# Whole projection groups at even steps, head outputs mostly at odd steps, in an adaLN transformer block

## The diff under test

A group of the projection, 6 matmuls, is issued whole behind the scores of an even step; before, 3 matmuls came at the odd step ahead of it and 3 at the even step. The scheduler of the head outputs counts 6 matmuls of other work at each even step (in the last pair up to step 22), which puts most outputs at odd steps. The waits for the weights' low parts move with the groups.

```diff
@@ y_schedule
         other = {t: 2 for t in range(STEPS) if t % QT in (CSTEP, CSTEP + 1) or t == T_AT}
+        groups = STEPS - QT if last else STEPS
+        other.update({t: YM + other.get(t, 0) for t in range(0, groups, 2)})
         if not last:
             other.update({t: 3 + other.get(t, 0) for t in range(STEPS - QT - 1, STEPS)})
-        elif phase:
-            other.update({t: 2 + other.get(t, 0) for t in range(YSUM[1] + 2, STEPS - QT - 1)})
         done = {t0 - 1: 0}
@@ TensorE, pair
                     run_scores(t, j % 2, t % 2)
-                    if not (first and t == 0) and not (last and ahead >= UNITS):
-                        if ahead >= UNITS and at == half == 0:
+                    if half and not (first and t == 0) and not (last and ahead >= UNITS):
+                        if at == 0 and ahead in (1, UNITS):
 
-                            pe.wait_ge(wqk_lo, p * 2 + 3 + (ahead - UNITS))
-                        if first and ahead == 2 and at == half == 0:
+                            pe.wait_ge(wqk_lo, p * 2 + (2 if ahead == 1 else 3))
+                        if first and ahead == 2 and at == 0:
 
                             pe.wait_ge(hT_lo, NB * DC)
-                        run_proj(p * (4 * UNITS) + 4 * ahead + at, ahead % UNITS, ORDER[at], half)
+                        for part in range(2):
+                            run_proj(p * (4 * UNITS) + 4 * ahead + at, ahead % UNITS, ORDER[at], part)
```

## The program it belongs to

```python
qkv = jnp.einsum('bsh,hf->bsf', h, w_qkv).reshape(b, s, 3, 16, 128)
scores = jnp.einsum('bhqd,bhkd->bhqk', q, k) / jnp.sqrt(jnp.float32(128))
probs = jax.nn.softmax(scores, axis=-1)
values = jnp.einsum('bhqk,bhkd->bhkd', probs, v)
out = jnp.einsum('bsf,fh->bsh', values, w_o)
x = x + ga * out
```

## Where the time went without the edit

| | before |
|---|---|
| time, median of 3 runs | 889.26 us (888.70 to 889.32) |
| profiled execution, its own time | 889.26 us |
| span of the profiled execution | 887.4 us |
| granted TensorE clock | 1.00 |
| TensorE busy | 867.2 us (98%) |
| VectorE busy | 771.6 us (87%) |
| ScalarE busy | 685.7 us (77%) |
| GpSimd busy | 561.6 us (63%) |
| TensorE waiting for ScalarE's exponential before scores | 0.5 us |

### Profiler output for the unedited kernel

The page is one execution under the profiler, slowest core; times in us unless marked ns, Lnnn a source line. Parts: engine busy times, 40 slices in busy tenths (PEclk is TensorE's granted clock), DMA queues, the critical chain, the costliest instruction groups (busy, mean ns, idle before and its releaser), DMA issues.

```text
span 887.4 us, 14019 instructions
## 1 busy us (share of the span) xinstructions
PE 867.2 (98%) x4138; PEld 717.8 (81%) x4138; DVE 771.6 (87%) x1013; ACT 685.7 (77%) x1663; POOL 561.6 (63%) x476
## 2 busy tenths in 40 slices
PE   5999999999999999999999999999999999999998
PEld 4888788887888888887888888888888787778887
DVE  6799888989898988998899889988999999987755
ACT  3788888887888888888888888978888888843332
POOL 4956956685577658675758575856676584863222
PEclk9999999999999999999999999999999999999999
DMA  9110001000100010000100010001000000000001
GB/s 276 30 57 1 1 0 48 1 1 1 36 12 0 1 36 12 0 0 4 45 0 0 1 47 0 0 1 46 2 0 1 1 0 1 1 1 13 18 19 48
DMA packets 18584, 16.99 MB, mean 19 GB/s; under 512 B 3552, under 2 KB 17760, under 8 KB 18528
## 3 DMA queue, kind: packets, MB, share of 16 engines
q1 hardware_dynamic: 18528, 16.40, 6.1%
HBM read 14.30 MB, written 2.10 MB: 18 GB/s over the span
## 4 chain that ended last, share of the span: by engine, by line
PE 79%; DVE 10%; issue 5%; ACT 4%; POOL 1%; DMA 0%; ACTq 0%; SPq 0%; DVEq 0%; POOLq 0%
PE score L893 33%; PE proj L863 16%; PE ybank L908 15%; DVE psumw L1255 4%; PE misc L930 3%; PE score L803 2%; ACT prob L745 2%; PE score L804 2%; PE score L805 2%; DVE nmax L1244 1%; DVE praw L1166 1%; PE ybank L805 1%; PE ybank L804 1%; PE ybank L803 1%; ACT ysc L658 1%
## 5 line engine op out<-in xcount | busy, mean ns | idle before, releaser
L893 PE MATMUL score<-qk 128*128 128x512 f32 x1536 | 401.0, 396 | 1.1 <-ACT prob L745 0.5
L1244 DVE TENSOR_REDUCE nmax<-score 128x1 f32<-128x1024 f32 x256 | 311.3, 1216 | 73.3 <-PE score L893 70.2
L893 PEld LDWEIGHTS score<-qk 128*128 128x128 f32 x1536 | 280.5, 188 | 60.0 <-ACT prob L745 5.4
L745 ACT ACTIVATE prob<-score,nmax 128x1024 f32<-128x1024 f32 x256 | 284.0, 1110 | 49.5 <-DVE nmax L1244 48.8
L450 POOL TENSOR_TENSOR qk<-praw,qk 128x512 fp32r<-128x512 f32 x124 | 200.2, 1614 | 190.2 <-ACT qk L627 190.2
L1255 DVE SCALAR_TENSOR_TENSOR psumw<-prob,rz,psumw 128x1024 f32<-128x1024 f32 x224 | 317.2, 1416 | 0.2
L463 POOL TENSOR_TENSOR attn<-attn,ysc 128x256 f32<-128x256 f32 x240 | 236.3, 988 | 49.6 <-ACT ysc L658 40.1
L624 ACT ACTIVATE praw<-proj 128x512 f32<-128x512 f32 x126 | 75.4, 599 | 57.2 <-PE proj L863 56.4
L658 ACT ACTIVATE ysc<-ybank,colsum 128x256 f32<-128x256 f32 x240 | 99.4, 468 | 11.1 <-POOL attn L463 9.9
L863 PE MATMUL proj<-hTh,wqkh 128*128 128x512 f32 x252 | 99.5, 395 | 1.4 <-DVE hTl L1183 1.4
L908 PE MATMUL ybank<-mvoh,hTh 128*128 128x512 f32 x248 | 97.4, 393 | 1.9 <-ACT ysc L658 1.9
(11 more groups left out here) (184 smaller groups left out, 1042.1 us busy)
## 6 DMA issues: line engine op xcount, KB each, us to landing
wraw<-in_L_attn_w_qkv SPq DMA_DIRECT2D x24, 256.0 KB, 2.9
woraw<-in_L_attn_w_o SPq DMA_DIRECT2D x8, 256.0 KB, 2.7
out<-attn SPq DMA_DIRECT2D x16, 128.0 KB, 1.7
x<-in_L_attn_x SPq DMA_DIRECT2D x3, 512.0 KB, 7.6
wdraw<-in_L_ffn_wq_down SPq DMA_DIRECT2D x1, 704.0 KB, 4.4
attn<-in_L_ffn_wq_gate SPq DMA_DIRECT2D x1, 640.0 KB, 8.6
attn<-in_L_ffn_wq_up SPq DMA_DIRECT2D x1, 640.0 KB, 6.0
prob<-in_L_wmod SPq DMA_DIRECT2D x1, 512.0 KB, 4.1
```

The costliest lines, as they stand in the source:

```text
L745: nc.scalar.activation(prob[:, t % 4, :], score[t % 2][:, :, :], ACT.Exp, bias=nmax[:, t % 4:t % 4 + 1], scale=1.0, accum_out=zsum[:, t % ...
L893: last = nc.tensor.matmul(score[buf][:, h, :], st[:, tile], mov[:, h * BANK:(h + 1) * BANK], start=n == 0, stop=n == 2)
L1244: nc.vector.tensor_reduce(nmax[:, t % 4:t % 4 + 1], score[t % 2][:, :, :], AX.XY, ALU.max, negate=True).then_inc(max_done, 1)
```

## Forecast, written ahead of the run

TensorE sets the pace with unchanged matmuls, so only its small waits count: net 0.2 to 0.3 us a pair times 7 pairs, 1.4 to 2 us more. Predicted 890.6 us, range 886.5 to 894.0.

## On the chip

The kernel now needs 1.6% more time.

| | before | after |
|---|---|---|
| time, median | 889.15 us (888.70 to 889.32, 4 runs) | 903.57 us (902.51 to 903.76, 4 runs) |
| ratio after / before | | 1.0159 (95%: 1.0147 to 1.0171) |
| span of the profiled execution | 887.4 us | 900.7 us |
| TensorE busy | 867.2 us | 877.3 us |
| VectorE, ScalarE busy | 771.6, 685.7 us | 771.2, 684.6 us |

The change costs 14.4 us. No engine has more work (TensorE's larger busy time holds short waits, as the windows show) and the clock is the same. First the answer to the earlier trace rows: windows of the changed kernel, columns as there.

What follows compares the result with a forecast made beforehand.

Steps and rivals of the forecast that it cites:

- The direction: Whole kernel: slower by over 0.2% had 0.39, within 0.2% 0.37, faster by over 0.2% 0.24.
- the mechanism with its places: Even steps: later projection end delays ScalarE's copy, then exponential; scores wait about 0.2 us after steps 30/31 and 18/19.
- The term of the start of a pair: Pair start: ScalarE's chain fixed, one matmul fewer behind step 31's scores; 0.2 us more, including the wait after step 30.
- 0.2 at steps 18 and 19: Steps 18 and 19: two outputs and a transpose group give TensorE 3.61 us against 3.81; about 0.2 us wait.
- a wait of 0.25 us for a bank: Step 21: the output waits about 0.25 us for a free bank, but an equal wait there falls away.
- a little at step 9: Step 9: banks' turn is late, so somewhat more than 0.2 us a pair; 0.2 to 0.3 us net.
- 1.36 + 0.04 + 2.41 = 3.81 us: Even steps: earliest start of scores two steps on, after the even step's scores end; before it was 3.13 us.
- The way to the other side: Pairs: whole outputs at odd steps give VectorE an even beat, shrinking waits; 0.4 us less a pair would end at 886.4 us.
- The rival: From the experiments, not the prediction: uneven steps on TensorE cost by themselves; no chance given.

## Looking back

### Why the prediction was wrong

The prediction was 890.6 us, 886.5 to 894.0; measured were 903.57 us, a loss of 14.4 us where about 1.5 was forecast. In what follows a step is one of the 32 of a pair of heads, and TensorE's leftover is the time between starts of its instructions beyond their usual widths, mean of pairs 1 to 6.

**The main cause.** Issued whole at the even step, a projection group ends 0.68 us later. ScalarE handles things in order: it waits for the group, copies it out (1.17 us), and only then takes the exponential that the scores two steps on need, or scales the output tile whose bank TensorE needs next. Whole groups at even steps without the new output schedule took 900.4 us, 11.1 us more than before; the new output schedule alone took 889.8 us, no change that can be measured; the last 3.2 of the 14.4 us appear only with both. Scaling tile 0 ahead of the copy, at the one step where it stood behind it, took the changed kernel from a ratio of 1.0159 to 1.0125 (899.6 us), and the leftover at step 21 from 0.67 to 0.12 us. With the copy also behind the exponential at the five even steps where TensorE had waited, it was 1.0090 (896.3 us), with TensorE's order unchanged; half of the loop's pairs then took 93.8 us, against 95.4 in the changed kernel and 93.5 before. So about 6 of the 14 us (1.0159 less 1.0090, times 889) are shown, by changing ScalarE's order alone, to come from what stands behind the late group; for the rest the trace shows where part of it lies.

**What held.** The direction, by a hair (slower had 0.39, no change 0.37), TensorE as the engine that sets the pace, and the mechanism with its places: steps 18, 21, 30 and 9 of a pair. TensorE's leftovers grew at just these, and at steps 4 to 6 and 13 and 14, which were missed. The term of the start of a pair, 0.2 us more, also held: 0.50 us came before the scores of step 0 and 0.34 us went before those of step 2.

**The steps that failed: the terms of the sum.** The prediction put 0.2 us a pair at the start, 0.2 at steps 18 and 19, at step 21 a wait of 0.25 us for a bank cancelled by an equal one that falls away, a little at step 9, and nothing elsewhere. These make 0.4 us and not the 0.2 that it went on with; by its own terms it was 2.8 us for seven pairs, 892 us, still 11 us short. Measured were 0.16 us at the start, 0.33 at steps 18 to 20, 0.53 at step 21, 0.37 at step 9, 0.28 at steps 4 to 6, 0.18 at 13 and 14: 1.88 us a pair with the 0.03 of all others. The largest miss is the bank at step 21. Three reasons for the sizes follow.

**When the copy starts.** The prediction had scores allowed 1.36 + 0.04 + 2.41 = 3.81 us after those of the even step end. The 0.04 was the distance from a piece of the chain of waits to a row of the timeline, and the two don't share an end: the chain puts a projection at 406.22 that the timeline of the kernel before starts at 406.06. Within the timeline alone, kernel before, step 2:

```profile
406.51 0.39 PE L863 MATMUL proj<-hTh,wqkl 128*128 128x512 f32 x1
...
406.94 0.60 ACT L624 ACTIVATE praw<-proj 128x512 f32<-128x512 f32 x1 [1.31 <-PE proj L863]
```

The copy starts 0.43 us after the start of the group's last matmul, 0.20 after the 0.227 us of its issue. The limit is 3.97 us, which the changed kernel meets to the digit (496.07 to 500.04). TensorE has 3.63 us of its own work after step 30, so the wait before the scores of step 0 was 0.34 us, not 0.2. Since the waits are differences of nearly equal times, 0.16 us nearly doubled them.

**The restart was not in the sum.** After such a wait TensorE's six scores take 1.48 to 1.50 us from their start to the next matmul's, not 1.36 (500.04 to 501.54, against 497.43 to 498.79). So each wait costs 0.12 to 0.14 us more: in the changed kernel at steps 0, 6, 14 and 20 of a pair, and inside 9 and 21, about 0.8 us together.

**A queue in front of the copy was overlooked.** The forecast had ScalarE free when a group ends. At step 4 of the pair shown it is still scaling tile 1 (419.13 to 419.84 in the changed kernel, with the group done at about 419.14), so the exponential there came late too: 0.28 us more at steps 4 to 6, half of it the restart. At step 21 the scale of output tile 0 stands behind the copy, which starts at 467.87: the output could start at 469.38 and starts at 469.91, 0.53 us of wait and 0.14 of restart instead of 0.25. And at steps 18 to 20 nothing fell away: those leftovers grew from 0.27 to 0.60.

**The last pair was taken as one more of the loop.** It grew by 1.5 us (90.9 to 92.4), with 0.61 us of wait before the scores of step 14 alone. Scaling tile 0 first doesn't act in this pair. With the copy behind the exponential at five steps that wait went and others came, 1.11 us at step 9 and 0.80 us before the scores of step 21, and the pair stayed at 92.4 us; with the exponential first at every step it took 91.5. Its cause is open beyond that wait.

**The way to the other side** was that an even beat for VectorE would save 0.4 us a pair. It didn't: VectorE's idle time before its maxima rose from 73.3 to 86.9 us. The rival, that uneven steps cost by themselves, isn't settled: with whole groups at the odd steps, which end early, the kernel still took 897.4 us, with 0.4 to 0.65 us left over at three steps of a pair where TensorE waits for VectorE. Steps too short for VectorE's work may do this, and so may its sums, which took 1.9 to 2.3 us instead of 1.27 there beside GpSimd.

**What stays open.** Of the 8 us that were left with the copy put behind, the trace gives about 3.2 to the three long pairs (1.0 to 1.2 us each over the short ones) and 1.5 to the last pair; 0.3 us in each of the loop's pairs are the start of a pair and step 9. The rest isn't placed. In the long pairs VectorE's sum at step 17 took 2.37 us beside GpSimd's subtraction, in the short ones 1.27. VectorE lost this collision in all six pairs of the changed kernel and in three of six before, where those three had 0.4 us more left over at steps 18 to 22. In the changed kernel it is worth nothing by itself, as far as one pair tells: with tile 0 scaled first VectorE won it once, and that pair took 95.0 us where its neighbours took 94.9. It counts once the copy no longer makes the exponential late.

### What to carry to other kernels

When work is regrouped on the engine that sets the pace, its amount is not the question: look at who waits for the end of each group, and at what stands behind that waiter in its in-order queue. Write down the deadline of each step, issue end plus latencies against the engine's own work until then, taken from one view of the trace alone; a kernel at 98% has slack of tenths of a microsecond, and every small wait carries a restart on top. A queue's order tuned for one grouping is wrong for another: the exponential first cost 57 us with halves and gained 2 to 3 with whole groups. And after taking a wait away, look where it comes back.

### What the runs showed of the hardware

VectorE's sum (two inputs in SBUF) and GpSimd's subtraction (inputs in SBUF) don't overlap when they start together: one takes its own time and the other is 1.1 us longer. Kernel before, pair 2, and changed kernel, pair 4:

```profile
265.88 2.41 POOL L437 TENSOR_TENSOR wqkl<-wraw,wqkh 128x512 fp32r<-128x512 f32 x1
```

```profile
265.88 1.27 DVE L1255 SCALAR_TENSOR_TENSOR psumw<-prob,rz,psumw 128x1024 f32<-128x1024 f32 x1
```

```profile
459.82 2.38 DVE L1256 SCALAR_TENSOR_TENSOR psumw<-prob,rz,psumw 128x1024 f32<-128x1024 f32 x1
459.83 1.29 POOL L437 TENSOR_TENSOR wqkl<-wraw,wqkh 128x512 fp32r<-128x512 f32 x1
```

Which of the two loses changed from pair to pair: at step 17 VectorE lost in pairs 1, 4 and 6 of the kernel before and in all of pairs 1 to 6 of the changed one. The Trainium skill, page "SBUF — State Buffer", section "SBUF: two separate sides", says that VectorE and GpSimd share a pair of ports as an exclusive lock, that whichever instruction starts first has it for its whole length, and that the other is blocked. By that rule the two take turns, and these rows agree: 2.41 beside 1.27 us, and 1.29 beside 2.38. The one that waits is longer by 1.1 us and not by the whole 1.27 or 1.29 of the other, and who starts first isn't told by starts this close: in the last two rows VectorE's start is the earlier one by 0.01 us, and VectorE is the one held up.

The second is the restart: TensorE's six scores behind a wait take 1.47 to 1.50 us instead of 1.36, in the changed kernel, behind gaps from under 0.05 us (before the scores of step 2) to 0.34 us alike; with whole groups and the old outputs it is 1.49 to 1.51 us behind gaps of 0.9 to 1.0 us. The granted clock was 1.00 in both.
